# Local attention: the queries' norms become the scale of the exponentials, and the value copy moves ahead of the maxima

## The diff under test

The inverse norms `rqk` get four slots, one per step modulo four, so that they live until the exponentials. POOL no longer multiplies the queries by theirs. Their norms are positive and belong to rows of the scores, so the exponentials take them as their scale, and the negated maxima are multiplied by them on VectorE, in a second instruction behind each reduction. The masked scores are scaled as well. The reduction writes its result into the values' bank of PSUM; for that the copy of the values comes ahead of both maxima instead of between them, VectorE waits for this copy, and TensorE's projection of the next values waits for the maxima.

```diff
-        rqk = sb("rqk", [P, 2, H2], at=la)
+        rqk = sb("rqk", [P, 4, 2, H2], at=la)
...
 POOL, in a step:
-                        for k, done in ((0, q_scaled), (1, k_scaled)):
-                            to = qkr[:, k, :].rearrange("p (h c) -> p h c", h=H2)
-                            pool.tensor_tensor(to, to, rqk[:, k, :].unsqueeze(2).broadcast_to([P, H2, DH]), ALU.mult)\
-                                .then_inc(done, 1)
+                        to = qkr[:, 1, :].rearrange("p (h c) -> p h c", h=H2)
+                        pool.tensor_tensor(to, to, rqk[:, r % 4, 1, :].unsqueeze(2).broadcast_to([P, H2, DH]), ALU.mult)\
+                            .then_inc(k_scaled, 1)
...
 ScalarE, in a step:
-                    def exps(k, s):
+                    def exps(k, s, of):
                         for c in range(PAIRS):
+                            h = 2 * c + k
                             act.activation(pbuf[:, s, k, c, :], PS[:, 3 + k, c * P:(c + 1) * P], ACT.Exp,
-                                           bias=nb[:, s, k, c:c + 1],
+                                           bias=nb[:, s, k, c:c + 1], scale=rqk[:, of, 0, h:h + 1],
                                            accum_out=rsum[:, s, k, c:c + 1]).then_inc(wexp_done, 1)
...
 TensorE, in a step:
                             else:
                                 wait(pe, v_kept, n)
+                                if scores:
+                                    wait(pe, max_ready, 2 * j)
...
-                        pe.wait_ge(q_scaled, j + 1)
+                        pe.wait_ge(qk_summed, j + 1)
...
 VectorE, in a step:
                     def maxima(k):
                         dve.wait_ge(sc_done, j + 1)
-                        dve.tensor_reduce(nb[:, w, k, :], PS[:, 3 + k, :].rearrange("p (c t) -> p c t", c=PAIRS),
-                                          AX.X, ALU.max, negate=True).then_inc(max_ready, 1)
+                        negmax = PS[:, 2, k * PAIRS:(k + 1) * PAIRS]
+                        ch.link(dve.tensor_reduce(negmax, PS[:, 3 + k, :].rearrange("p (c t) -> p c t", c=PAIRS),
+                                                  AX.X, ALU.max, negate=True))
+                        dve.tensor_tensor(nb[:, w, k, :], negmax, rqk[:, (r - 1) % 4, 0, k:H2:2], ALU.mult)\
+                            .then_inc(max_ready, 1)
...
-                    if scores:
-                        maxima(1)
                     if proj:
                         keep_values()
+                        if scores:
+                            dve.wait_ge(v_kept, n + 1)
                     if scores:
+                        maxima(1)
                         maxima(0)
```

More of the change, by code:

```diff
@@ L352, in network_kernel @@
             sems("late_filled hs_ready qp_done kp_done vp_done sq_ready ssq_ready parts_ready")
-        (qk_summed, q_scaled, k_scaled, qkT_done, qkT_kept, v_kept, sc_done, max_ready, wexp_done) = \
-            sems("qk_summed q_scaled k_scaled qkT_done qkT_kept v_kept sc_done max_ready wexp_done")
+        (qk_summed, k_scaled, qkT_done, qkT_kept, v_kept, sc_done, max_ready, wexp_done) = \
+            sems("qk_summed k_scaled qkT_done qkT_kept v_kept sc_done max_ready wexp_done")
         (pn_ready, pT_done, pT_kept, pv_done, oTs_ready, wo_done, xw_ready) = \
@@ L873, in step @@
                         ch.link(pool.tensor_scalar(rin[:], ssq[:, u, :, :], 1e-24, None, ALU.max))
-                        ch.link(pool.tensor_tensor(rqk[:].rearrange("p a h -> p (a h)"),
+                        ch.link(pool.tensor_tensor(rqk[:, r % 4, :, :].rearrange("p a h -> p (a h)"),
                                                    rin[:].rearrange("p a h -> p (a h)"),
@@ L1151, in step @@
                         act.wait_ge(max_ready, 2 * m + 2)
-                        exps(0, u)
+                        exps(0, u, (r - 2) % 4)
                     if scores:
@@ L1173, in step @@
                         wait(act, pT_done, j - 1)
-                        exps(1, 1 - u)
+                        exps(1, 1 - u, w)
                     if output:
@@ L1954, in step @@
                         dve.tensor_tensor(x, PS[:, 7, 0:C], x, ALU.add).then_inc(xw_ready, 1)
+                    if proj:
+                        keep_values()
+                        if scores:
+                            dve.wait_ge(v_kept, n + 1)
                     if scores:
                         maxima(1)
-                    if proj:
-                        keep_values()
-                    if scores:
                         maxima(0)
-                tile_steps(dve, step, ch, 2)
+                tile_steps(dve, step, ch, 4)
                 dve.wait_ge(xw_ready, (l + 1) * NT)
```

## The program it belongs to

```python
def l2norm(t):
    return t / jnp.clip(jnp.linalg.norm(t, axis=-1, keepdims=True), 1e-12)
...
def _layer(x, wqkv, qs, ksc, wo, lg, lb, w1, b1, w2, b2):
    h = shift_token(x)
    qkv = h @ wqkv
    q, k, v = jnp.split(qkv, 3, axis=-1)      # 8 heads of 64
...
    q = l2norm(q) * qs
    k = l2norm(k) * ksc
    q, k = rotary_xpos(q, k)
    o = local_attention(q, k, v)              # softmax(8 q k^T + window mask) v
    x = x + o @ wo
...
```

## The kernel as it stood

| | |
|---|---|
| time, median of 3 runs | 2120.95 us (2120.24 to 2122.22) |
| profiled execution, its own time | 2118.02 us |
| its span | 2116.2 us |
| granted clock of TensorE, mean | 0.929 |
| busy over the span: PE, PEld, DVE, ACT, POOL | 84%, 44%, 72%, 61%, 43% |
| busy in 1300 to 1500 us: PE, PEld, DVE, ACT, POOL | 181.5, 124.0, 169.7, 143.3, 180.0 us |
| chain that ended last, whole span: PE, POOL, DVE, issue, ACT | 50%, 15%, 12%, 11%, 8% |

### Profiler output for the unedited kernel

One profiled execution on the slowest core, in us unless ns is written; L12 is line 12 of the kernel. 1 busy time (PEld: TensorE's weight loads), 2 busy tenths in 40 slices (PEclk: granted clock), 3 DMA queues, 4 the chain that ended last, 5 costly groups with the idle time before them and its releaser, 6 DMA issues.

```text
span 2116.2 us, 42924 instructions
## 1 busy us (share of the span) xinstructions
PE 1767.6 (84%) x13221; PEld 932.6 (44%) x13296; DVE 1517.1 (72%) x2850; ACT 1292.4 (61%) x3208; POOL 908.3 (43%) x895
## 2 busy tenths in 40 slices
PE   5899998999999996179948869989979598998793
PEld 2122222222222226168835536666656366666562
DVE  3888887888889945235558658888846488888466
ACT  2577776877878884045536647777733467777431
POOL 3422000000000005745566459888911389898312
PEclk8899999999999997589969989999989799999897
DMA  4343332322233114122220301111100011111000
GB/s 114 92 110 85 60 59 53 73 50 51 58 65 69 34 27 129 50 59 61 61 67 26 93 18 29 27 30 29 27 6 0 10 28 29 30 25 31 11 0 40
DMA packets 106424, 101.24 MB, mean 48 GB/s; under 512 B 19040, under 2 KB 79584, under 8 KB 105760
## 3 DMA queue, kind: packets, MB, share of 16 engines
q1 hardware_dynamic: 101920, 90.37, 19.0%
q0 software_dynamic: 4352, 8.95, 1.2%
HBM read 43.10 MB, written 39.26 MB: 39 GB/s over the span
## 4 chain that ended last, share of the span: by engine, by line
PE 50%; POOL 15%; DVE 12%; issue 11%; ACT 8%; DMA 1%; SPq 1%; DVEq 0%; POOLq 0%; ACTq 0%
PE PS L1289 10%; PE PS L1276 10%; PE PS L1250 6%; POOL rqk L874 4%; POOL qkr L880 4%; PE PS L1412 4%; DVE mx L1636 3%; PE PS L1598 3%; POOL xbuf L787 3%; PE PS L1420 3%; POOL qkr L886 2%; ACT pbuf L1140 2%; PE PS L1606 2%; PE PS L1533 2%; PE PS L1457 2%
## 5 line engine op out<-in xcount | busy, mean ns | idle before, releaser
L1636 DVE TENSOR_REDUCE mx<-PS 128x2 f32<-128x1024 f32 x512 | 603.2, 1221 | 112.7 <-PE PS L1250 110.7
L935 ACT ACTIVATE probs<-PS 128x512 f32<-128x512 f32 x1024 | 550.4, 597 | 168.4 <-PE PS L1276 163.4
L1276 PE MATMUL PS<-qst,kst 128*128 128x512 bf16 (+1 forms) x949 | 300.5, 390 | 16.8 <-issue 10.5
L718 POOL CAST mparts<-mneg 128x16 bf16<-128x16 f32 x32 | 6.3, 198 | 645.5 <-DVE mneg L1640 645.5
L1289 PE MATMUL PS<-probs,vaug 128*32 128x512 f32 x2048 | 275.8, 611 | 6.0 <-ACT probs L935 0.8
L1140 ACT ACTIVATE pbuf<-PS,nb 128x128 f32<-128x128 f32 x512 | 183.6, 389 | 66.1 <-DVE nb L1931 66.1
L874 POOL TENSOR_TENSOR rqk<-rin,neghalf 128x16 f32<-128x16 f32 x64 | 207.6, 3244 | 5.3
L1510 PE MATMUL PS<-wl,hs 128*128 128x512 f32 x384 | 187.8, 626 | 9.0 <-DVE prod L1919 5.0
L1250 PE MATMUL PS<-kst,qst 64*128 64x512 bf16 x1024 | 168.6, 396 | 31.6 <-DMA kst<-parts_dram 10.5
L1276 PEld LDWEIGHTS PS<-qst,kst 75*128 75x128 bf16 (+1 forms) x1024 | 67.0, 98 | 264.9 <-ACT probs L935 229.9
L886 POOL TENSOR_TENSOR qkr<-qkr,rqk 128x512 f32<-128x512 f32 x128 | 156.5, 1244 | 11.7 <-POOL qkr L880 11.7
(11 more groups left out here) (252 smaller groups left out, 3290.2 us busy)
## 6 DMA issues: line engine op xcount, KB each, us to landing
xbuf<-zeros SPq DMA_DIRECT2D x32, 645.0 KB, 7.7
veven<-vodd SPq DMA_DIRECT2D x129, 128.0 KB, 2.3
qst<-parts_dram SPq DMA_DIRECT2D x288, 32.0 KB
kst<-parts_dram SPq DMA_DIRECT2D x288, 32.0 KB
xt<-xbuf SPq DMA_DIRECT2D x72, 64.5 KB, 1.9
parts_dram<-parts SPq DMA_DIRECT2D x6, 768.0 KB, 4.6
wpk<-in_moe_w SPq DMA_DIRECT2D x16, 256.0 KB, 4.6
yg<-ybuf SPq DMA_DIRECT2D x16, 256.0 KB, 3.2
```

The source lines that it names most:

```text
L935: act.activation(probs[:, s % 2, h, :], PS[:, score_bank(u, s, h), :], ACT.Exp).then_inc(exp_done, 1)
L1276: pe.matmul(PS[:, score_bank(u, s, h), :], kst[rows, u, h, kt * P:(kt + 1) * P], qst[rows, u, h, 512 * half:512 * half + 512], start=True, ...
L1636: dve.tensor_reduce(mx[:, half, k % 2, h:h + 2, k % 8 // 2], PS[:, bank:bank + 2, :], AX.X, ALU.max, negate=True).then_inc(ring_used, 1)
```

## Expected

POOL's two-step chain bounds the step, but the nearly as tight VectorE-ScalarE ring grows to about 9.8 us, less 0.1 to 0.2. Expected 9.5 to 9.6, 0.15 a step: plus 9 us, minus 2, giving 2128 us (2109 to 2143).

## On the chip

The edit cost 2.9% of the run time.

The changed kernel took 2180.9 us (median of 4 runs, 2178.45 to 2184.63) against 2120.59 us before: 1.0287 of it, 95% interval 1.0273 to 1.0302, some 60 us slower.

What follows compares the result with a forecast made beforehand.

Steps and rivals of the forecast that it cites:

- The ring that binds: Local attention: VectorE and ScalarE close a ring with 0.55 us of slack, growing to about 9.8 us a step.
- POOL's chain: Local attention, two-step chain through POOL's power, sum and scalings; one scaling less shortens it 1.25 us, 0.6 a step.
- the forecast's way round: Ring from exponentials, copy and squares through VectorE's sum of squares, second normalization, products, value copy, maxima, multiplication; about 9.8 us.
- The added work on VectorE: Two 128x4 multiplications, 0.25 to 0.3 us each with waits, and the 0.68 us value copy moved ahead of the maxima.
- the forecast's own terms: Attention step: 9.39 - 0.55 + 0.7 + 0.28, about 9.8 us, less perhaps 0.1 to 0.2; expected 9.5 to 9.6.
- what was to be given back: VectorE's normalization, 1.50 us, beside fewer POOL accesses: perhaps 0.1 to 0.2 us back a step.
- Added: Costs counted in local attention: two VectorE multiplications, 0.25 to 0.3 us each with waits, one between first maxima and exponentials.
- the forecast's 0.55: Slack in us of the VectorE and ScalarE ring, read from VectorE's idle time ahead of the first reduction.
- The other side: Attention: normalization and sum of squares start much earlier without POOL, half the chain's 0.6 us a step kept; faster 0.26.
- The forecast's alternative: Whole kernel at 2105 us if half of the POOL chain's 0.6 us a step is kept; chance of faster 0.26.
- TensorE's projection of the values waits for the second maxima at no cost: Local attention, TensorE: V's projection waiting for the second maxima should cost nothing.

## Review

### Why the prediction had the sign right and the size wrong

The forecast was 2128 us, 7 us slower; the kernel became 60 us slower (2180.9 us), above the range of 2109 to 2143. The main cause of the measured outcome is an operand: the exponentials now read their scale from a column of SBUF, one value for each partition, which costs each of them about 86 ns (476 against 390 ns), eight times a step, on a chain without slack. With the scale made a constant and all else of the change kept, the kernel took 2125.2 us, 0.27% over the kernel before in place of 2.87%. The copy of the values ahead of the maxima is the second cause, on the same chain: put back between them it gave 37 us (2143.6 us). Both removed gave 87 us, more than the 60 that were lost: at 2094.0 us the kernel is faster than the one before, since then the shorter work of POOL counts too.

- **The ring that binds: right in its engines, wrong in one stretch.** The forecast held that taking one scaling from POOL would not pay, as VectorE and ScalarE close a ring that was nearly as long as POOL's chain. So it was: in the changed kernel's timeline the ring is closed without a gap, 10.32 us, and POOL waits 2.9 us a step for its input. But the forecast led the ring from the squares through VectorE's sum of squares to the second normalization. The measured one goes through four more exponentials on ScalarE, for which VectorE waits 0.54 us after the sum of squares, and 0.18 us even with the constant scale. In the kernel before the two ended together (1408.57 and 1408.55), as the first normalization, 1.50 us beside POOL, held the sum of squares up. In the changed kernel it takes 0.69 us, the exponentials take longer, and ScalarE's way is the longer one. Less these waits, the forecast's way round would be an estimated 9.78 us with the scale column, close to its 9.8 by chance, and 9.41 without it.
- **The added work on VectorE: right in kind and nearly in size.** The multiplication takes 0.16 us, 0.20 with the start of what follows (forecast: 0.25 to 0.3), and the copy ahead of the maxima 0.72 (forecast: 0.7). Without the scale column the step was 9.59 us, forecast 9.5 to 9.6. That this agrees is partly luck: the forecast's own terms, 9.8 less 0.1 to 0.2, give 9.6 to 9.7, and what was to be given back (the normalization beside fewer POOL accesses, indeed faster) gives the ring nothing, as that normalization lies ahead of VectorE's waits of 0.56 and 0.54 us. With the copy put back between the maxima and the negated maxima in another bank of PSUM the usual step was 9.67 us in place of 10.32, and the time 2143.6 us.
- **The step that failed: "Added" counted no cost on ScalarE.** The sum took the exponentials at their old duration, although the diff gives each a third input. In the timelines four of them start 0.44 us apart, 0.35 before; two groups of four lie in the ring: 1.76 against 1.39 us and 1.94 against 1.58, together 0.73 us a step. Over 62 steps that is 45 us of the 56 that the constant scale gave back. The three steps lengthened by the clock (below) add 3.4 us. Most of the rest is not of this operand: in the profiled executions the attention's first projection started at 1243.7 against 1237.7 us, after a part of the program that is the same in both. In the Trainium skill, "ScalarE: Activation LUTs", section "What ACT_TABLE_LOAD costs", each such [128,1] pointer operand adds about 93 ns to an ACTIVATE; the trace agrees within 7 ns (86).
- **The same operand is cheap where there is slack.** Given to the kernel before, as a column of ones, it cost 0.88% (2135.2 us), not the 2.6% that it cost in the changed kernel: VectorE's wait for the scores fell from 12.3 to 1.3 us in 200 us and hid most of the rest. The slack was used up once; the copy, the multiplication and the longer exponentials all drew on it. The run with neither the column nor the copy in the ring had 8.95 us a step; less 0.20 for the multiplication this puts the ring before at 8.75 us, which is also the shortest step that the kernel before had. Against its mean step of 9.32 us the slack was 0.57 us, and the forecast's 0.55 was right.
- **The other side, that the earlier start of normalization and squares keeps part of POOL's saving: not seen with the change as it is.** The saving is real but hidden: with constant scale and the copy between the maxima the kernel took 2094.0 us, 1.1% less than before, with usual steps of 8.95 us against a mean of 9.32, although the multiplications were added. The forecast's alternative had 2105 us.
- **TensorE's projection of the values waits for the second maxima at no cost: nothing seen against it.** 1.2 us of TensorE's waits in 200 us were for this, and TensorE was not in the ring.
- **Falls of TensorE's clock: a side effect.** Three steps of the first layer took 11.64, 11.09 and 11.64 us in place of 10.32, 3.4 us together; the second layer had none. In each of them TensorE had stood 2.15 us ahead of a transpose, and then worked at a lower granted clock (0.66, 0.72 and 0.72 over the 5 or 6 us in question), so in part the lower of its two levels, 1.2 in place of 2.4 GHz. The second of the three:

```profile
1412.00:1418.00 6.00, 4.67 (x64) 3.75 (x66) 5.09 (x13) 2.41 (x5) 5.27 (x2) 0.72 0.09 21
```

The row is of the busy times by stretch: PE, PEld, DVE, ACT and POOL in us, granted clock, DMA share, GB/s.

What stays open: the scaling that POOL was spared was not put back by itself, so its worth is read from POOL's idle time and from the faster kernel. Nor was it tested why POOL's power of 128x16 takes 2.92 us on average in the four kernels whose exponentials have a scale column and 3.24 to 3.34 in the four without.

### What to carry to other kernels

Moving a factor from one engine into an operand of another isn't free: price the operand by comparing instructions of the same shape with and without it, then count how many stand on the chain. Where two chains are within a few per cent of each other, shortening one buys no more than their difference, while everything added to the other counts in full once its slack is gone, so list all the additions to that ring on every engine before trusting the slack to cover one. A small reduction result that VectorE reads again while POOL works is better left in PSUM.

### What the runs showed of the hardware

- A column as scale added 86 ns to an exponential of 128x128 (390 to 476), whatever it held, and starting back to back didn't hide it: the distance between starts grew from 0.35 to 0.44 us.
- A multiplication of four elements per partition, both inputs in SBUF, took 1.53 us beside POOL's sum and ended with it; with one input in PSUM it took 0.16 us beside the same sum. Two kernels that differed from their counterparts in this tile's place (and in the bank's waits) were 81 and 100 us slower: 2224.5 against 2143.6, and 2193.7 against 2094.0. Not all of that is the longer multiplication itself: the granted clock from 1300 to 1500 us was 0.92 and 0.95 there, against 1.00 in their counterparts. The Trainium skill, "SBUF — State Buffer", section "SBUF: two separate sides", has VectorE and GpSimd share one pair of ports as an exclusive lock, taken by a VectorE operation with two SBUF inputs against a GpSimd one that reads SBUF, for the whole instruction. By that rule the length of the blocked instruction doesn't matter; the trace agrees, with an instruction of 0.16 us blocked for nearly 1.4 us.
